# Left half's column sums moved into the unit loop, and one weight slice loaded into the place they free

**Profile.** One profiled execution on the slowest core, in us unless ns is written; L12 is line 12 of the kernel. 1 busy time (PEld: TensorE's weight loads), 2 busy tenths in 40 slices (PEclk: granted clock), 3 DMA queues, 4 the chain that ended last, 5 costly groups with the idle time before them and its releaser, 6 DMA issues.

```text
span 350.0 us, 7339 instructions; the slowest of 8 cores (340.4 to 350.0 us)
## 1 busy us (share of the span) xinstructions
PE 280.7 (80%) x2920; PEld 199.7 (57%) x2920; DVE 201.1 (57%) x402; ACT 189.6 (54%) x375; POOL 61.1 (17%) x90
## 2 busy tenths in 40 slices
PE   0869688776657889999999998999795696998850
PEld 0223232366646788999977877533485664776520
DVE  0133344363320694776797878799563116999990
ACT  0556576361210694656658788699542006677820
POOL 0000500010000212222000000000200004899930
PEclk9998999998798996999999999999999697557875
DMA  6999999999998003665655488491589930799994
GB/s 153 305 334 340 339 350 348 341 341 318 315 349 286 10 2 123 205 210 187 204 177 192 166 267 274 167 310 39 225 300 330 316 129 1 320 369 356 355 353 167
DMA packets 17773, 86.38 MB, mean 247 GB/s; under 512 B 2432, under 2 KB 3148, under 8 KB 11468
## 3 DMA queue, kind: packets, MB, share of 16 engines
q1 hardware_dynamic: 16704, 85.21, 71.9%
q10 hardware_dynamic: 1036, 0.71, 1.0%
HBM read 69.13 MB, written 16.78 MB: 245 GB/s over the span
## 4 chain that ended last, share of the span: by engine, by line
PE 48%; DMA 19%; DVE 15%; issue 7%; SPq 6%; ACT 2%; POOL 0%; DVEq 0%; ACTq 0%; POOLq 0%
PE k_banks L965 14%; DMA k_x<-in_x 11%; PE k_banks L656 9%; SPq L464 6%; DMA w_ring<-in_w 5%; PE k_banks L1165 5%; PE k_banks L860 4%; DVE k_x L1213 4%; DVE p_g L847 3%; PE k_banks L208 3%; DMA p_xt<-in_xt 2%; PE k_banks L220 2%; PE k_banks L630 2%; PE k_banks L229 2%; PE k_banks L355 2%
## 5 line engine op out<-in xcount | busy, mean ns | idle before, releaser
L965 PE MATMUL k_banks<-once_wscaled,p_xt 128*128 128x128 f32 x512 | 66.6, 282 | 1.3 <-DMA p_xt<-in_xt 0.9
L965 PEld LDWEIGHTS k_banks<-once_wscaled,p_xt 128*128 128x128 f32 x512 | 62.6, 196 | 3.7 <-DVE k_x L1079 2.5
L208 PE MATMUL k_banks<-k_x,once_rows_h 128*64 128x512 f32 x168 | 44.9, 659 | 19.9 <-DMA k_x<-in_x 19.0
L1079 DVE TENSOR_TENSOR k_x<-k_x,k_banks 128x1024 f32<-128x1024 f32 x32 | 39.0, 1219 | 24.7 <-ACT k_banks L1025 24.7
L1025 ACT ACTIVATE k_banks<-k_banks 128x1024 f32<-128x1024 f32 x32 | 32.3, 1009 | 29.8 <-PE k_banks L860 29.7
L516 ACT ACTIVATE first_squares<-k_x 128x1024 bf16<-128x1024 f32 x32 | 33.5, 1048 | 18.8 <-DMA k_x<-in_x 18.8
L1213 DVE TENSOR_TENSOR k_x<-k_x,k_banks 128x1024 f32<-128x1024 f32 x32 | 38.3, 1216 | 3.3 <-PE k_banks L1165 2.7
L656 PE MATMUL k_banks<-w_ring,m_xw 128*32 128x128 f32 (+2 forms) x828 | 31.5, 291 | 8.5 <-issue 5.5
L532 DVE COPY w_rows<-k_banks 128x512 f32<-128x512 f32 x16 | 11.1, 691 | 44.8 <-PE k_banks L208 44.8
L1165 PE MATMUL k_banks<-p_g,k_inv_h 102*128 102x512 f32 x64 | 31.6, 588 | 5.5 <-DVE p_g L1203 3.9
L656 PEld LDWEIGHTS k_banks<-w_ring,m_xw 128*32 128x32 f32 (+1 forms) x828 | 27.0, 119 | 11.8 <-issue 10.0
(11 more groups left out here) (116 smaller groups left out, 369.0 us busy)
## 6 DMA issues: line engine op xcount, KB each, us to landing
w_ring<-in_w SPq DMA_DIRECT2D x26, 1024.0 KB, 14.6
k_x<-in_x SPq DMA_DIRECT2D x16, 1024.0 KB, 30.7
p_xt<-in_xt SPq DMA_DIRECT2D x32, 512.0 KB, 3.7
out<-k_x SPq DMA_DIRECT2D x32, 512.0 KB, 4.5
late_ring<-in_w SPq DMA_DIRECT2D x4, 1024.0 KB, 16.6
m_w<-in_w SPq DMA_DIRECT2D x3, 1024.0 KB, 7.0
first_raw_sel<-in_sel ACTq DMA_DIRECT2D x1, 310.0 KB
f_cols<-in_cols_w SPq DMA_DIRECT2D x1, 132.0 KB, 3.5
```

Source lines behind the costliest of these rows:

```text
L208: mm = self.nc.tensor.matmul(self.pd(n)[RP * a:RP * (a + 1)], self.k["rows_h"][:, j * RP:(j + 1) * RP], src(a, j), start=(j == 0), stop=(j ...
L965: nc.tensor.matmul(by_column[:, :, 2 * i:2 * i + 2], xt[:, slot(n), (i * J + j) * P:(i * J + j + 1) * P], k["wscaled"][:].rearrange("p (o ...
L1079: nc.vector.tensor_tensor(here, here, z[:, n % 2].rearrange("p j (c w) -> p j c w", w=WB), ALU.add).then_inc(added, 1)
```

**Old kernel.**

| what | value |
| --- | --- |
| median of three runs | 353.79 us |
| the profiled execution's own time: its span, slowest core (6) | 350.0 us (cores 340.4 to 350.0) |
| busy: TensorE, VectorE, ScalarE, GpSimd | 280.7, 201.1, 189.6, 61.1 us |
| last tile's residual matmuls end, core 6 | 221.8 us |
| first matmul of unit 8 (the tail begins) | 224.84 us |
| chain of waits from 224.84 to 238.67 us | TensorE only (L208, L220, L229) |
| chain of waits from 239.19 to 246.41 us | VectorE only, but for short issue times |
| weight loads issued, core 6 | slices 2 to 5 from 222.52, slice 6 at 242.68, slices 7 and 8 at 249.44, slices 9 to 15 from 254.81, slice 16 at 267.62 us |
| layer 1's mix, first matmul and end of its last select | 253.63 and 290.8 us |

**Computes.**

```python
def _gn(v, G=32, eps=1e-5):
    g = v.reshape(B_, H_, W_, G, C_ // G)
    m = jnp.mean(g, axis=(1, 2, 4), keepdims=True)
    s = jnp.var(g, axis=(1, 2, 4), keepdims=True)
    return ((g - m) / jnp.sqrt(s + eps)).reshape(v.shape)

def _L0_conv_ref(X, W_res, b_res, fw0, fw1):     # 16 x 16 modes, top and bottom
    res = X @ W_res + b_res
    ...
    return jax.nn.silu(Xo + res)

def _L1_conv_ref(X, kernel_re, kernel_im):       # 17 columns ky, 32 rows kx
    kernel = kernel_re + 1j * kernel_im
    Xf = jnp.fft.rfftn(X, axes=(-3, -2), norm='forward')
    Yf = jnp.zeros(Xf.shape[:-1] + (Co,), dtype=Xf.dtype)
    Yf = Yf.at[:, :M0F, :M1].set(jnp.einsum('xyij,bxyj->bxyi', kernel[:M0F, :M1], Xf[:, :M0F, :M1]))
    Yf = Yf.at[:, -M0B:, :M1].set(jnp.einsum('xyij,bxyj->bxyi', kernel[-M0B:, :M1], Xf[:, -M0B:, :M1]))
    return jnp.fft.irfftn(Yf, axes=(-3, -2), s=(s1, s2), norm='forward')

x = x + _L0_conv_ref(_gn(x), ...)
x = x + _L1_conv_ref(_gn(x), ...)
```

**Change tried.** The left half's column sums, three parts, are issued by TensorE inside the loop, after unit 9, where before they stood behind unit 15. They need the zeroed banks (`spectrum.zero`) and all units of the left half kept, so VectorE's memset moves ahead of the loop and its widening of the left half's sums behind unit 8. The widened left sums get a buffer of their own, outside `u`. Early slices become 8: slice 7 is loaded as soon as the left column sums and the widening are done, while slice 6 still waits for the last unit's row sums and slice 8 for all column sums.

```diff
@@ pixels0
+    LEFT_AT = QT + 1
@@ def sync(sync)
         sync.wait_ge(pixels, TILES)
-        for r in range(len(W1_AT), weights.early - 1):
+        for r in range(len(W1_AT), weights.early - 2):
             weights.load(sync, r)
+        sync.wait_ge(left_summed, 1)
+        sync.wait_ge(norm.widened, 1)
+        weights.load(sync, weights.early - 1)
         sync.wait_ge(F.summed, UNITS)
-        weights.load(sync, weights.early - 1)
+        weights.load(sync, weights.early - 2)
@@ def tensor(pe)
         for n in units_after:
             unit(n)
-        pe.wait_ge(cols_in, 16)
-        pe.wait_ge(F.kept, QT)
-        sum_columns(nc, cs, u, tab, 0, 0)
+            if n == LEFT_AT:
+                pe.wait_ge(cols_in, 16)
+                pe.wait_ge(F.kept, QT)
+                pe.wait_ge(spectrum.zeroed, 1)
+                sum_columns(nc, cs, u, tab, 0, 0)
+                sum_columns(nc, cs, u, tab, 2, 0)
+                sum_columns(nc, cs, u, tab, 1, 0).then_inc(left_summed, 1)
         F.turn(pe, UNITS - 1)
-        sum_columns(nc, cs, u, tab, 1, 0)
-        pe.wait_ge(spectrum.zeroed, 1)
-        sum_columns(nc, cs, u, tab, 2, 0)
         pe.wait_ge(F.kept, UNITS)
         spectrum_tensor(nc, pe, next_lay, u, tab, combine, held, cs, sp, ps, spectrum)
@@ def vector(dve)
+        half_image(dve, QT)
+        spectrum.zero(nc, banks)
         for n in units_after:
             if n + 1 in folded.units:
                 fold(n + 1, 0)
                 fold(n + 1, 1)
             unit(n)
-        spectrum.zero(nc, banks)
-        dve.wait_ge(F.kept, UNITS - 1)
-        norm.widen_sums(0, u)
+            if n == QT:
+                dve.wait_ge(F.kept, QT)
+                norm.widen_sums(0, u)
         keep(UNITS - 1)
@@ build
+            wide_left = p.sb("wide_left", [P, P])
...
-            wide1 = p.sb("wide", [P, 1 + V, P])
+            wides = p.sb("wide", [P, V, P])
+            wide1 = [wides[:, 0], wide_left[:], wides[:, 1]]
...
-        weights1 = Weights(t, "w1", slots(ring1[:, 3:5], ring1[:, 0:2], ring1[:, 5:7], ring1[:, 2:3], of_u), d["w1"], ring1.shape[1])
+        weights1 = Weights(t, "w1", slots(ring1[:, 3:5], ring1[:, 0:2], ring1[:, 5:7], ring1[:, 2:3], of_u), d["w1"], ring1.shape[1] + 1)
```

More of the change, by code:

```diff
@@ L282, in groups @@
             return a.rearrange("p (a g b) -> p a g b", a=1, b=1).broadcast_to([P, 2, GROUPS, CG])
-        self.nc.vector.tensor_tensor(self.wide[:, n].rearrange("p (h g c) -> p h g c", h=2, c=CG), groups(a), groups(b), ALU.add).then_inc(self.widened, 1)
+        self.nc.vector.tensor_tensor(self.wide[n].rearrange("p (h g c) -> p h g c", h=2, c=CG), groups(a), groups(b), ALU.add).then_inc(self.widened, 1)
     def widen_squares(self):
@@ L296, in tensor @@
         one = self.k["ones"][:, 0:1]
-        self.nc.tensor.matmul(ps[:, 0:1], self.wide[:, 0], one, start=True, stop=True, skip_group_check=True)
+        self.nc.tensor.matmul(ps[:, 0:1], self.wide[0], one, start=True, stop=True, skip_group_check=True)
         for v in range(V):
-            mm = self.nc.tensor.matmul(ps[:, 1:2], self.wide[:, 1 + v], one, start=(v == 0), stop=(v == V - 1), skip_group_check=True)
+            mm = self.nc.tensor.matmul(ps[:, 1:2], self.wide[1 + v], one, start=(v == 0), stop=(v == V - 1), skip_group_check=True)
         mm.then_inc(self.sums, 1)
@@ L445, in forward0 @@
     F = Forward(nc, t, k, k["a_rows"], lambda n: pd[:, n % 2], lambda n: tr[:, n % 2])
-    norm = Norm(nc, t, k, ss, k["a_wide"], True)
+    norm = Norm(nc, t, k, ss, [k["a_wide"][:, n] for n in range(1 + V)], True)
     x_in = t.sems("x_in", CHUNKS)
@@ L884, in pixels0 @@
     xt_in, cols_in, spectrum = t.sems("xt_in", XT), t.sem("cols_in"), Spectrum(t, norm)
-    pixels, silu, added, squared_a, squared_d = (t.sem(n) for n in ("pixels", "silu", "added", "squared_a", "squared_d"))
+    names = ("pixels", "silu", "added", "squared_a", "squared_d", "left_summed")
+    pixels, silu, added, squared_a, squared_d, left_summed = (t.sem(n) for n in names)
     tab = cols_w1[:, 0:V * C].rearrange("p (v m) -> p v m", v=V)
@@ L1274, in build @@
             rows1, squares = p.sb("rows", [P, Forward.BUFS, BANK]), p.sb("squares", [P, 2, 2, CG * J * P], BF16)
-            p.sb("gap", [P, Inverse.WIDE * C * QW - (V * C + 4 * L1.KYR) - U - BUFFERS - spec_size(L1) - 8])
+            wide_left = p.sb("wide_left", [P, P])
+            p.sb("gap", [P, Inverse.WIDE * C * QW - (V * C + 4 * L1.KYR) - U - BUFFERS - P - spec_size(L1) - 8])
             spec1 = p.sb("spec", [P, spec_size(L1)])
```

**Predicted.** TensorE, then VectorE, bound the tail; full DMA engines and TensorE's instruction loading bound the mix. A mix start 1.6 us later less 0.8 us given back makes +0.8 us: 354.6 us, 8 times in 10 between 351.0 and 357.2.

**After the run.** The kernel needs nearly the same time, 0.46% more.

The changed kernel takes 355.22 us against 353.62 us (medians of 18 runs each). The ratio is 1.0046, 95% interval 1.0023 to 1.0068, so it is slower by about 1.6 us. A few executions of either kernel take up to 22 us longer, with the cores of one die at a lower clock; they count in the medians and are left out of the ratios. The profiled execution has a span of 354.7 us on its slowest core, 4 (345.7 to 354.7).

A forecast was written before the change was run, and what follows sets the result against it.

The forecast's parts named there:

- the tail's middle gets about 2.5 us longer: After unit 9, left column sums add 1.9 us and the memset's delay 0.6, so unit 10 starts about 2.5 us later.
- the tail's end gets 0.8 us shorter: At the tail's end, VectorE's memset and widening leave the chain, about 0.8 us, 0.59 of it the memset.
- The net: Between tail and mix: 2.5 us added less 0.8 removed, so the mix starts some 1.6 us later.
- TensorE's gaps of 2.7 and 3.9 us in the mix: In the mix, 2.69 and 3.92 us of issue time, about 126 matmuls apart, are slow instruction loading, not missing weights.
- the last slice lands 1.6 us earlier than before: In the weight loads, slice 7 fills idle DMA time: 3.2 us gained less the 1.6 us later mix start.
- 0.5 to 1 us of it come back in the mix: If instruction loading paces the mix, it shortens by only 0.5 to 1 us, as loading gets free lanes sooner.
- +1.6 - 0.8 = +0.8 us: Whole kernel: the mix starts 1.6 us later, 0.8 us is given back, so the time grows by 0.8 us.

The follow-up runs named there:

- both fillers: Changed kernel plus unused filler matmuls where the left column sums had stood: four of 512 and one of 64 columns, ratio 1.0129; four of 256 columns, ratio 1.0098.

**Why the prediction was right, and which steps missed.**

The forecast was 354.6 us and a loss of 0.8 us; measured were 355.22 us, 1.6 us more than before (ratio 1.0046, 1.0023 to 1.0068). The direction and the place of the loss were right and its size was half of what was measured. The range, 351.0 to 357.2 us, was wide enough to hold a gain as well, so that the time lies in it says little.

In what follows, the tail is units 8 to 15 of layer 1's forward transform, which run after the last tile; the statistics are the group norm's, behind it; and the mix is layer 1's product with its 17 slices of weights, the stage after that. Times are counted from the end of the last tile's addition.

The main cause of the outcome: the left half's column sums, 2.02 us of TensorE's time, were moved from a place where TensorE had slack (behind the last unit's row sums) into the unit loop, where TensorE is the chain of waits without a gap. The last unit is kept after 23.45 to 23.48 us instead of 21.61 to 21.66, and the mix starts 1.83 us later in five of eight cores. With the sums put back at their old place, and slice 7 loaded behind them, the mix started after 28.88 to 28.92 us again, as before the change, and the ratio was 0.9982 (0.9941 to 1.0024). With slice 7 alone loaded late and the sums left in the loop, the last unit was kept after 23.44 to 23.49 us and the ratio was 1.0055 (1.0019 to 1.0090): so it is the sums.

Point by point:

- The forecast: the tail's middle gets about 2.5 us longer, 1.9 for the sums and 0.6 for VectorE's memset ahead of them. Right in kind. The start of unit 15's fold moved by 2.83 us (14.41 to 17.24). With the sums put back it was at 15.20, so 2.04 us are the sums and 0.79 us the memset of 0.59 us, which now stands ahead of the fold that unit 9's row sums wait for (they take 2.05 us instead of 1.26). The forecast had the memset delay the copy that the column sums wait for instead.
- The forecast: the tail's end gets 0.8 us shorter, as the memset and VectorE's widening of the left half's sums go. It was 1.0 us (7.22 to 6.23 us from that fold to the last unit kept). The net, 1.6 us in the forecast (2.5 less 0.8 is 1.7), was 1.83. But moving the memset and widening brings nothing by itself: what the end gains, unit 9 loses. With the sums at their old place the tail was 0.14 us shorter and the mix started no earlier, since TensorE was then the chain to the tail's end.
- The forecast: TensorE's gaps of 2.7 and 3.9 us in the mix are instruction loading and no waits for weights. Right, and now shown. In the changed kernel each of the 22 gaps of over 0.5 us ends 1.1 to 1.6 us behind the end of a DMA packet of 16,384 bytes of the kind "instruction". With TensorE reading one resident slice in all steps, gaps of 4.06, 2.33 and 3.19 us stood at the same instructions, 127 and 126 matmuls apart; with the traffic of slices 9 to 16 cut to 64 of 2048 columns no gap was left, and the mix took 25.6 to 27.1 us instead of 34.7 to 40.0. The Trainium skill, page "Runtime: NRT & Kernel Launch", section "Instruction fetch mechanics", states that an engine's instructions are refilled in blocks of 256. By that, the trace agrees: 127 matmuls with a weight load each are 254 instructions, close to 256.
- The forecast: with 1 MB sent ahead the last slice lands 1.6 us earlier than before, and 0.5 to 1 us of it come back in the mix. This step failed. The last slice landed 62.0 us after the last addition instead of 59.8, in the mean of eight cores, so 2.2 us later. The estimate added up the DMA engines' work and left out what lets them start: slice 9 needs the place that step 0 of the mix frees, so it follows the mix's start, 31.9 us instead of 30.0 in core 0. Before, slices 7 and 8 filled the time until then. With slice 7 gone ahead only slice 8 does, and in core 0 the DMA engines stand at a share of 0.16 and 0.07 for 3 us. With slice 7 loaded late again, all else left changed, the last slice landed at 62.6, so in one execution of each, sending it early moved the last landing by 0.6 us and not by 3.2; the mix took 37.7 us in the mean, beside 37.8 with it early, and the ratio was 1.0055 (1.0019 to 1.0090), beside 1.0046. The times alone would allow 0.5 to 1 us; nothing in the traces shows it.
- So the sum was +1.6 - 0.8 = +0.8 us, and the runs gave +1.83 and about nothing back, beside the measured +1.6. Both terms missed to the same side, and no error made up for another.
- Not foreseen: in three of eight cores TensorE's granted clock fell to 0.50 in the statistics, since TensorE had less to do there (1.6 of 3.0 us busy in the core that fell first), and their mix started 1.6 to 3.1 us later still. With four short matmuls of unused result in that place the mix started after 30.70 to 30.73 us in all eight cores, but the ratio was 1.0098 (1.0059 to 1.0137). So the fall comes from the change, and no part of the 1.6 us could be laid to it. Why the fillers did not help stays open.

**What to carry to other kernels.**

Work that an engine does while another holds the chain is free where it stands; before it is moved forward, see whether the engine is the chain at the new place, and what it will be idle for at the old one. A load that is started early brings the last one forward only if the loads behind it can start sooner too: find out whose step frees their places. And where a dense stream of instructions runs beside full DMA engines, gaps at fixed distances in the program, in the middle of a step too, point to instruction loading; see whether an instruction packet ends shortly before the engine resumes. Here less traffic took the gaps away, and one slice sent sooner did not.

**What the runs showed of the hardware.**

- Instruction loading beside full DMA engines cost TensorE two to four gaps in each core's mix, 0.6 to 4.1 us long in the kernel before and the changed one, at places 126 or 127 matmuls apart. Each ended 0.9 to 1.6 us behind the end of an instruction packet of 16,384 bytes. The mix took 34 to 42 us with about 320 GB/s of weight traffic, and 25.6 to 27.1 us with nearly none.
- TensorE's clock in the statistics: where TensorE had its work taken from the end of the tail, it fell to 0.50 there in 11 of 32 cores (changed kernel 3, late slice 3, one resident slice 1, thin traffic 4); where sums or fillers stood in that place, in 0 of 32 (before, sums put back, both fillers). At some time in the mix it fell to 0.50 in every core of the kernel before and of the changed one, for 3.4 or 6.8 us at a time, so one core's profile does not tell what a change does to the clock.
- With the clock at 1.00, a filler matmul of 512 columns took 0.86 us where a column sum of 512 columns took 0.51 (1.72 and 1.01 for two); the fillers' stationary operand has 128 columns and the sums' 64, and the two sums of a part go to different halves of the output's partitions.
